# One place for TensorE's weight checks, and the order of two waits ahead of an attention step

### What is the reference?

```python
for i in range(NUM_BLOCKS):            # 8
    residual = x
    Q = fmap(x @ Wq[i] + bq[i])        # fmap(t) = elu(t) + 1
    K = fmap(x @ Wk[i] + bk[i])
    value = x @ Wv[i] + bv[i]
    KV = jnp.einsum('nsh,nsh->nh', K, value)
    Ksum = jnp.sum(K, axis=1)
    Z = 1.0 / (Q * Ksum[:, None, :] + EPS_ATTN)
    V = Q * KV[:, None, :] * Z
    attn_out = gelu(V @ Wo[i] + bo[i])
    x = _ln(attn_out + residual, ln1_s[i], ln1_b[i])
    residual = x
    h = gelu(x @ W1[i] + b1[i])        # 128 -> 512
    ff_out = gelu(h @ W2[i] + b2[i])   # 512 -> 128
    x = _ln(ff_out + residual, ln2_s[i], ln2_b[i])
```

### Which lines change?

TensorE's waits for the weights of a layer (`qkv`, `wo`, `w1`, `w2`) are taken out of the steps that use them. A new function `weights_landed(l)` waits for `w1` and `w2` of layer l and for `qkv` and `wo` of layer l+1; it is called once in each layer, after the bias matmuls of chain 1 and ahead of a run of nine fillers. Layer 0 keeps its own checks of `qkv` and `wo`. Two waits for `y1` ahead of the up projection are gone. On VectorE, `attend` of chain 0 now lists the wait for `neg_a` ahead of the one for `recip`; chain 1 keeps the old order.

```diff
     def proj_qk_halves(l, c):
         for j in range(BLK):
             pe.wait_ge(s.x_full[c], BLK * l + j + 1)
-            if j == 0:
-                pe.wait_ge(s.qkv_loaded, 3 * DMA * (l + 1))
...
     def proj_q(l, c):
         pe.wait_ge(s.x_full[c], l + 1)
-        pe.wait_ge(s.qkv_loaded, 3 * DMA * (l + 1))
+        if l == 0:
+            pe.wait_ge(s.qkv_loaded, 3 * DMA)
...
     def proj_o(l, c):
         pe.wait_ge(s.v_ready[c], l + 1)
-        pe.wait_ge(s.wo_loaded, DMA * (l + 1))
+        if l == 0 and c == 0:
+            pe.wait_ge(s.wo_loaded, DMA)
...
+    def weights_landed(l):
+
+        pe.wait_ge(s.w1_loaded, DMA * (l + 1))
+        pe.wait_ge(s.w2_loaded, DMA * (l + 1))
+        if l + 1 < LAYERS:
+            pe.wait_ge(s.qkv_loaded, 3 * DMA * (l + 2))
+            pe.wait_ge(s.wo_loaded, DMA * (l + 2))
...
     def up_halves(l, c, j):
         pe.wait_ge(s.x1_full[c], BLK * l + j + 1)
-        if j == 0:
-            pe.wait_ge(s.w1_loaded, DMA * (l + 1))
-            pe.wait_ge(s.y1[c], BLK * (l + 1))
...
     def up(l, c, k):
         if k == 0:
             pe.wait_ge(s.x1_full[c], BLK * (l + 1))
-            pe.wait_ge(s.w1_loaded, DMA * (l + 1))
-
-            pe.wait_ge(s.y1[c], BLK * (l + 1))
...
     def down(l, c, k):
         pe.wait_ge(s.gelu_h[c], FC * l + k + 1)
-        if k == 0:
-            pe.wait_ge(s.w2_loaded, DMA * (l + 1))
...
     def down_half(l, c, k, j):
         if j == 0:
             pe.wait_ge(s.gelu_h[c], FC * l + k + 1)
-        if k == 0 and j == 0:
-            pe.wait_ge(s.w2_loaded, DMA * (l + 1))
...
         bias_o(l, 1)
         bias_ff(l, 1)
+        weights_landed(l)
         keep_warm(m.ps_k[0], 0, 9)
...
     def attend(l, c):
-        dve.wait_ge(s.recip[c], l + 1)
-        dve.wait_ge(s.neg_a[c], l + 1)
+        if c == 0:
+            dve.wait_ge(s.neg_a[c], l + 1)
+            dve.wait_ge(s.recip[c], l + 1)
+        else:
+            dve.wait_ge(s.recip[c], l + 1)
+            dve.wait_ge(s.neg_a[c], l + 1)
```

### What does the profiler show before the change?

One profiled execution on the slowest core, in us unless ns is written; L12 is line 12 of the kernel. 1 busy time (PEld: TensorE's weight loads), 2 busy tenths in 40 slices (PEclk: granted clock), 3 DMA queues, 4 the chain that ended last, 5 costly groups with the idle time before them and its releaser, 6 DMA issues.

```text
span 184.0 us, 3753 instructions; the slowest of 8 cores (183.2 to 184.0 us)
## 1 busy us (share of the span) xinstructions
PE 173.1 (94%) x1235; PEld 155.5 (85%) x1235; DVE 136.5 (74%) x554; ACT 136.9 (74%) x274; POOL 55.0 (30%) x128
## 2 busy tenths in 40 slices
PE   7799999999999999999999999999999999999993
PEld 7689898979897989798979897989798979898892
DVE  0697987588758875887588758875887588757783
ACT  2675399589958995899589958995899589957360
POOL 3414223223322332233223332333232323232411
PEclk9999999999999999999999999999999999999998
DMA  4366457666000000000000000000000000000001
GB/s 104 83 150 183 119 182 202 163 200 181 11 2 0 0 4 0 0 0 5 0 0 2 4 0 0 2 4 0 0 0 4 0 0 2 4 0 0 0 4 59
DMA packets 12195, 7.68 MB, mean 42 GB/s; under 512 B 1160, under 2 KB 11024, under 8 KB 12176
## 3 DMA queue, kind: packets, MB, share of 16 engines
q1 hardware_dynamic: 11504, 6.92, 13.7%
q10 hardware_dynamic: 672, 0.52, 1.1%
HBM read 7.18 MB, written 0.26 MB: 40 GB/s over the span
## 4 chain that ended last, share of the span: by engine, by line
PE 45%; ACT 19%; DVE 18%; POOL 7%; issue 5%; DMA 3%; POOLq 0%; DVEq 0%; ACTq 0%
PE ps_h L573 12%; PE ps_vo L598 8%; POOL rstd L1502 7%; PE ps_vo L611 4%; PE ps_h L559 4%; ACT L791 4%; DVE z L1144 3%; PE ps_h L517 3%; PE ps_vo L660 3%; ACT rec L847 3%; DMA raw_tern<-in_w_up 3%; DVE y L1122 3%; PE ps_h L526 2%; ACT rec L858 2%; ACT x_fm L906 2%
## 5 line engine op out<-in xcount | busy, mean ns | idle before, releaser
L791 ACT ACT_TABLE_LOAD x34 | 43.6, 1283 | 2.4 <-issue 1.9
L1502 POOL TENSOR_TENSOR rstd<-mv,minus_half 128x1 f32<-128x1 f32 x48 | 25.9, 551 | 53.1 <-DVE mv L1137 53.1
L881 ACT ACTIVATE h<-ps_h,par 128x256 f32<-128x256 f32 x64 | 26.9, 473 | 7.6 <-PE ps_h L573 4.7
L422 PE MATMUL ps_k<-ones 128*128 128x128 f32 x196 | 25.2, 277 | 0.0
L573 PE MATMUL ps_h<-x_fm,w 128*128 128x256 f32 x96 | 24.2, 388 | 0.0
L422 PEld LDWEIGHTS ps_k<-ones 128*128 128x128 f32 x196 | 23.3, 192 | 0.0
L1144 DVE TENSOR_SCALAR z<-y,mv,rstd 128x128 f32<-128x128 f32 x48 | 16.5, 344 | 5.1 <-POOL rstd L1502 4.5
L573 PEld LDWEIGHTS ps_h<-x_fm,w 128*128 128x128 f32 x96 | 17.0, 190 | 1.9
L598 PE MATMUL ps_vo<-w,h 128*128 128x128 f32 x128 | 17.9, 275 | 0.0
L598 PEld LDWEIGHTS ps_vo<-w,h 128*128 128x128 f32 x128 | 16.6, 193 | 0.8
L1122 DVE TENSOR_TENSOR y<-ps_h,g 128x128 f32<-128x128 f32 x32 | 9.1, 283 | 8.3 <-ACT g L872 4.8
(11 more groups left out here) (163 smaller groups left out, 421.5 us busy)
## 6 DMA issues: line engine op xcount, KB each, us to landing
w<-in_W SPq DMA_DIRECT2D x16, 256.0 KB, 3.2
qkv<-in_Wk SPq DMA_DIRECT2D x8, 64.0 KB, 2.9
qkv<-in_Wq SPq DMA_DIRECT2D x8, 64.0 KB, 2.6
qkv<-in_Wv SPq DMA_DIRECT2D x8, 64.0 KB, 3.1
wo<-in_Wo SPq DMA_DIRECT2D x8, 64.0 KB, 2.0
raw_tern<-in_w_up ACTq DMA_DIRECT2D x1, 256.0 KB, 4.7
x_tm<-in_x SPq DMA_DIRECT2D x2, 128.0 KB, 4.5
raw_tern<-in_w_down ACTq DMA_DIRECT2D x1, 256.0 KB, 5.5
```

Source lines behind the costliest of these rows:

```text
L422: pe.matmul(ps[:, 2 * SEQ * bank:2 * SEQ * bank + P], m.ones[:, 0:P], m.ones[:, 0:P], start=True, stop=True)
L791: act.preload_act_table_set(name)
L881: act.activation(m.h[c][:, k, :], m.ps_h[c][:, k * SEQ:(k + 1) * SEQ], ACT.Gelu_apprx_tanh, bias=m.par[:, col:col + 1]).then_inc(s.gelu_h[ ...
L1502: pool.tensor_tensor(m.rstd[i][c][:, j:j + 1], m.mv[i][c][:, j, 1:2], m.minus_half[:, 0:1], ALU.pow).then_inc((s.rstd1, s.rstd2)[i][c], 1)
```

### How long did it take before?

| what | value |
|---|---|
| median of 3 runs | 186.03 us (185.93 to 186.15) |
| the profiled execution | 185.92 us, span 184.0 us |
| TensorE matmul busy | 173.1 us (94%), 1235 matmuls |
| VectorE busy | 136.5 us (74%) |
| ScalarE busy | 136.9 us (74%) |
| GpSimd busy | 55.0 us (30%) |
| DMA | 7.68 MB, mostly in the first three tenths of the span |

### Faster or slower?

The kernel now needs 0.52% more time.

| | before | after |
|---|---|---|
| median | 185.93 us (11 runs, 185.82 to 187.33) | 187.06 us (11 runs, 186.53 to 203.68) |
| ratio after / before | | 1.0052, 95% interval 1.0029 to 1.0075 |
| profiled execution: time | 185.92 us | 186.91 us |
| its longest core span | 184.0 us | 183.8 us |
| time minus longest span | 1.92 us | 3.11 us |

The changed kernel is slower by 0.5%, about 1.0 us. In the profiled executions the spans do not show the loss: the longest is 0.2 us shorter than before, and the whole difference lies outside the span.

The account below looks back on a forecast made before the run. The prediction took one chain of waits over all engines, period 18.43 us per layer, as the bound. From 186.03 us it subtracted 0.1 us for the exposed wo check, other terms zero: 185.93 us, range 185.5 to 186.35.

Parts of the forecast that it names:

- so their removal gives nothing: TensorE's dense stretch: removed checks of both layers' weights and y1 are hidden under running matmuls; gain zero.
- 186.03 - 0.1 us: Whole kernel: starting time minus the one exposed check's gain over 8 layers, giving 185.93 us.
- The gain of 0.1 us: Removed wo check ahead of chain 1's projection: about 0.01 us in each of 8 layers.
- strongest way to slower: Four checks delay fillers, so the second turn starts 0.05 us later per layer: 186.4 us; slower by over 0.2%: 0.12.
- TensorE's stretch from the turn to the last down projection is dense, and checks in it are hidden: TensorE in a layer: matmuls end to end from 84.83 to 92.83 us, no issue time between them.
- The check of wo ahead of chain 1's projection costs 0.01 us, 0.1 us in all: Chain 1's projection, waiting for vf: start 0.06 us after it, against 0.05 us for the turn after z.
- The four new checks stand ahead of fillers and cost nothing: Ahead of the fillers: at 0.01 to 0.05 us each, first turn moves from 83.94 to at most 84.14 us, harmlessly.
- All weights have landed in the later layers: Later layers: all weights have long landed there; no size given.
- Chain 0's vf gains a few hundredths that end in slack: Chain 0's vf on VectorE: gains or loses a few hundredths of a us, absorbed by 0.46 us of slack.

Follow-up runs that it names:

- the kernel before without covered waits: Kernel before, checks in their old places, without TensorE waits an earlier wait covers (qkv, wo, w1, w2) and without y1 waits; ratio 0.9978 (0.9948 to 1.0008).

### Why was the prediction wrong?

The prediction was 185.93 us, no measurable difference. Measured were 187.06 us, slower by 0.52% (interval 0.29 to 0.75%), outside its range of 185.5 to 186.35 us.

**The main cause.** What costs the time is that waits are gone from TensorE's program, though they held nothing where they stood, and not the new place of the checks. The change leaves out more waits of TensorE than it adds, so the program has 3706 recorded instructions instead of 3753. With 16 waits that hold nothing put back (those for y1, ahead of the up projections), and the weight checks left in their new place, the ratio to the kernel before was 0.9998 (0.997 to 1.0026), and the time exceeded the span of the longest core by 1.88 to 1.97 us in 12 of 12 runs. With TensorE's part of the change alone, again 3706 instructions, 7 of 9 runs exceeded it by 2.64 to 3.39 us, and the ratio was 1.003 (1.0002 to 1.0058). Across all kernels, 92 runs with 3721 instructions or more exceed their longest span by 1.88 to 2.04 us, while 14 of 30 runs with 3706 or 3695 instructions do so by 2.16 us or more. That the length of the program is what counts is the simplest reading of this; one other is left, named below.

How the shorter program costs time is read from the traces and less firmly shown. The DMA queue q8 loads instructions in packets of 16,384 bytes, about one in a layer, and its times move when only TensorE's program changes. Before, the tenth and last packet came at 176.2 to 177.3 us on every core, under running work. In the profiled execution of the changed kernel it came at 185.4 and 186.1 us on two of eight cores, about 2 us after their last recorded instruction, and the execution took 3.11 us longer than its longest span instead of 1.92 us. With the 16 waits put back the packet came at 177.5 to 179.6 us on all cores. What the execution waits for behind the last recorded instruction no trace shows.

The Trainium skill ("Runtime: NRT & Kernel Launch", Instruction fetch mechanics) states that each engine's instructions are refilled in blocks of 16 KiB, 256 instructions, by a DMA queue that its sequencer drives, and that the cost is mostly hidden. The packets of q8 agree in size, with 16,384 bytes; a second instruction queue, q14, has packets of 8,192 bytes. "Mostly" fits these traces as well: under running work the packets cost nothing that can be seen in the layer period, and the tenth, where it comes late, goes with the longer time.

**The step that failed** is "so their removal gives nothing", said of the checks that lie hidden under running matmuls, and with it the sum, 186.03 - 0.1 us. Within the layers it is true. But the sum took the 186.03 us of before as the chain inside the span plus a constant, and asked of the 47 instructions only what they cost where they stand. Their removal cost 0.52%, about 1.0 us, and putting 16 of them back took it away. The gain of 0.1 us did not come either. The prediction's strongest way to slower, the four new checks holding back the second turn (TensorE's transpose of the second half of chain 1's z, on the chain of waits) by 0.05 us in a layer, did not happen: that turn starts 0.04 us after its z (84.04 to 84.08 us), before 0.05 us.

Point by point:

- *TensorE's stretch from the turn to the last down projection is dense, and checks in it are hidden.* Held. The same pieces follow each other without a gap from 84.44 to 92.43 us, and the layer period is 18.41 us after and 18.43 us before.
- *The check of wo ahead of chain 1's projection costs 0.01 us, 0.1 us in all.* Not seen. That projection waits for vf, the tile that VectorE makes for it, and starts 0.06 us after it with the check and 0.06 us without it. Seven layers take 128.87 to 129.03 us after and 128.89 to 129.03 us before, on eight cores each.
- *The four new checks stand ahead of fillers and cost nothing.* Held. The first turn starts 0.05 us after its z (83.50 to 83.55 us), so the fillers are done in time; the second waits for its z as before. With the checks in this place and the 16 y1 waits put back, the kernel is level with the one before.
- *All weights have landed in the later layers.* Held: the last one lands by 48.8 us on every core of the profiled execution. In layer 0 too the first turn behind the new checks is not held back (28.11 to 28.53 us, before 28.03 to 28.64 us).
- *Chain 0's vf gains a few hundredths that end in slack.* Held: it starts 0.04 us after neg_a instead of 0.11 us, and its projection ends 0.53 us before the table load does. This order alone gave a ratio of 1.0012 (0.9979 to 1.0045).

**What stays open.** In 6 of the 9 compared runs of the changed kernel the time exceeds the longest span by only 1.92 to 2.03 us, and the longest span itself is long, 184.5 to 186.2 us, while 10 of 11 runs of the kernel before in the same comparison took at most 186.15 us in all. Two things seen in other traces make a span long. One is a late packet that meets the output stores: their issue took 1.05 us longer with one at 181.5 us (the changed kernel shortened to 3695 instructions). The other is a ternary weight that arrives late before layer 0 (seen with either part of the change alone). Long spans as such are not the work of the change: on two further chips 9 of 22 and 12 of 28 runs of the kernel before have one over 184.75 us. Whether a shorter program makes them more frequent is open: 18 of 30 runs with 3706 or 3695 instructions have one, and 36 of 92 runs with more. So the 1.0 us is not divided between the loss outside the spans and the longer spans.

The packet itself is not shown to be what costs the time outside the spans. Only one trace has both, the packet after the end and the longer time. In a second (3695 instructions) one core loads it 1.5 us after its end, and the time is 1.97 us above the longest span. In a third (TensorE's part alone) three cores load it at 185.4 to 186.0 us, and a core of 185.8 us hides what it may cost. Nor was it shown that the kernel before, shortened to 3706 instructions without the new function, is slow: the attempt came out at 3721. So something else that goes with the two edits together, the look-ahead and the missing y1 waits, is not excluded; either without the other costs nothing (ratios 0.9998 and 0.9984). Why some cores load the packet late and others never is open too.

### What carries over to other kernels?

Compare the time of the profiled execution with its longest span before and after a change. Where that difference moves, as here from 1.92 to 3.11 us, that part of the loss is not on the chain of waits, and no row of a layer will show it. Instructions taken out of a long unrolled program, even ones that wait for nothing, shift the later instruction packets (here the ninth by about 3 us for 47 instructions). Look for the last one near the end; where it comes late, try a handful of idle instructions, as 16 of them took the whole loss away here.

### What did the runs show of the hardware?

- Satisfied waits left out of a program of some 3700 instructions can make it slower, by 0.3 to 0.5% here. With 3706 or 3695 instructions, where the traces have the tenth instruction packet at 179.2 to 186.1 us or not at all, 14 of 30 runs exceed the longest span by 2.16 to 3.39 us; with 3721 or more it comes at 176.2 to 179.6 us and 92 of 92 runs exceed it by 1.88 to 2.04 us. The tenth packet itself takes 0.9 to 1.5 us in the traces.
- The instruction packets of one engine can go with a delay of another engine: with a q8 packet at 181.5 us SyncE took 3.14 us to issue its four output stores, with one at 179.2 us on another core 2.36 us, and on the 62 other cores of the eight traces, where no q8 packet meets the stores, 2.09 us.
- After a short idle time early in the program TensorE's matmuls can take almost twice as long. With attend's order alone, after 0.81 us without work, six fillers took 1.49 us, and the granted clock was 0.50 (1.2 GHz) from 8 to 10 us. With TensorE's part alone, after 0.94 us without work, they took the same 1.49 us, though the granted clock in that stretch is shown as 1.00 (2.4 GHz). There, with the late weight before it, this put layer 0 off by 2.5 us (27.06 against 24.55 us). Idle time of this length does not always do it: after 0.66 us on another core, and after 0.81 us in the kernel before without covered waits, they took 0.83 us at a granted clock of 1.00.
- A wait that is satisfied already cannot be seen in the start of the next instruction: the projection starts 0.06 us after its releaser with two waits or with one.
